# Three chunks of W2 made at other places in TensorE's order

**Profile.** How to read it: one execution, slowest core, us unless ns; L and a number is a source line. 1 busy time by engine, 2 the same in 40 slices (tenths; PEclk the granted TensorE clock), 3 DMA queues, 4 the chain that set the end, 5 groups by cost and what they waited for, 6 DMA issues and landing times.

```text
span 132.9 us, 2115 instructions; the slowest of 8 cores (130.1 to 132.9 us)
## 1 busy us (share of the span) xinstructions
PE 119.9 (90%) x799; PEld 82.7 (62%) x799; DVE 100.9 (76%) x252; ACT 40.1 (30%) x73; POOL 10.6 (8%) x20
## 2 busy tenths in 40 slices
PE   6619999999999999999999889989999999999560
PEld 6517858586848585858677456554855588756340
DVE  3079946994599999995462788979999999836842
ACT  1259941454800411112550048015750011000000
POOL 7887000000000000000000000000000000000000
PEclk9955899999999999999999999999999999999995
DMA  3899999999969999999999999999999999999964
GB/s 98 195 310 337 337 290 320 353 363 321 348 242 330 313 318 297 291 394 343 321 340 350 303 350 358 353 326 335 375 343 335 343 358 335 338 344 295 390 239 158
DMA packets 8703, 42.15 MB, mean 317 GB/s; under 512 B 979, under 2 KB 979, under 8 KB 4726
## 3 DMA queue, kind: packets, MB, share of 16 engines
q1 hardware_dynamic: 8496, 41.95, 93.3%
q10 hardware_dynamic: 198, 0.08, 0.3%
HBM read 39.93 MB, written 2.10 MB: 316 GB/s over the span
## 4 chain that ended last, share of the span: by engine, by line
PE 85%; DMA 6%; DVE 4%; issue 1%; ACT 0%; DVEq 0%; SPq 0%
PE ps L317 18%; PE ps L408 17%; PE ps L321 16%; PE ps L318 16%; DMA w_raw<-in_w 6%; PE ps L437 3%; PE ps L438 3%; PE ps L465 2%; DVE xt L797 2%; PE ps L398 2%; PE ps L352 2%; PE ps L416 1%; PE ps L355 1%; PE ps L492 1%; PE ps L358 1%
## 5 line engine op out<-in xcount | busy, mean ns | idle before, releaser
L317 PE MATMUL ps<-xs_hi,w_hi 128*128 128x512 f32 x60 | 25.1, 418 | 0.0
L753 DVE SCALAR_TENSOR_TENSOR products<-w_ring,h_rows 128x512 f32<-128x512 f32 x40 | 24.7, 682 | 0.0
L321 PE MATMUL ps<-xs_hi,w_lo 128*128 128x512 f32 x60 | 23.5, 391 | 0.0
L318 PE MATMUL ps<-xs_lo,w_hi 128*128 128x512 f32 x60 | 23.4, 390 | 0.0
L317 PEld LDWEIGHTS ps<-xs_hi,w_hi 128*128 128x128 f32 x60 | 11.2, 187 | 8.9 <-issue 5.3
L408 PE MATMUL ps<-w_ring,hidden 128*32 128x256 f32 (+2 forms) x232 | 16.5, 406 | 0.0
L317 PE MATMUL ps<-x_hi,down_hi 128*128 128x512 f32 x32 | 13.0, 407 | 0.0
L321 PEld LDWEIGHTS ps<-xs_hi,w_lo 128*128 128x128 f32 x60 | 11.3, 188 | 2.5
L318 PEld LDWEIGHTS ps<-xs_lo,w_hi 128*128 128x128 f32 x60 | 11.3, 188 | 2.2 <-issue 0.2
L321 PE MATMUL ps<-x_hi,down_lo 128*128 128x512 f32 x32 | 12.5, 391 | 0.0
L318 PE MATMUL ps<-x_lo,down_hi 128*128 128x512 f32 x32 | 12.5, 390 | 0.0
(11 more groups left out here) (118 smaller groups left out, 168.7 us busy)
## 6 DMA issues: line engine op xcount, KB each, us to landing
w_ring<-in_w SPq DMA_DIRECT2D x21, 1024.0 KB, 14.4
late_ring<-in_w SPq DMA_DIRECT2D x5, 1024.0 KB, 18.0
w_sb<-in_w SPq DMA_DIRECT2D x3, 1024.0 KB, 13.9
w_raw<-in_w SPq DMA_DIRECT2D x3, 1024.0 KB, 12.1
xt<-in_x SPq DMA_DIRECT2D x4, 512.0 KB, 9.8
out<-xt SPq DMA_DIRECT2D x8, 256.0 KB, 3.0
w_raw<-in_w SPq DMA_DIRECT2D x2, 512.0 KB, 8.7
w_raw<-in_base_down SPq DMA_DIRECT2D x1, 1024.0 KB, 10.6
```

Of the source, the lines that this page charges most:

```text
L317: pe.matmul(bank, w[0], m[0], start=start, stop=False)
L318: pe.matmul(bank, w[0], m[1], start=False, stop=False)
L321: return pe.matmul(bank, w[1], m[0], start=False, stop=stop)
L753: dve.scalar_tensor_tensor(out=products[:, summed[0] % NB], in0=homes[HOME[slot]][:, g * DIM:(g + 1) * DIM], scalar=1.0, in1=h_rows[:, b], ...
```

**Old kernel.**

| what | us |
|---|---|
| median of 3 runs | 135.55 (135.11 to 135.62) |
| the profiled execution's own time | 134.65 |
| its span, slowest core (core 1) | 132.9 |
| spans of the 8 cores | 130.1 to 132.9 |
| TensorE matmul busy | 119.9 (90%) |
| VectorE busy | 100.9 (76%) |
| ScalarE busy | 40.1 (30%) |
| main DMA queue, share of 16 engines | 93.3% |
| opening bias matmul of a piece, at 78.17 | 0.38, the next matmul starts 0.31 after it |
| the chunk before the last: issued, and from issue to landing | 100.3, 22.8 |

**Computes.**

```python
# L0, then x = x + L0
ys = cond * scale;  d = rsqrt((ys*ys) @ (W*W) + EPS)
x = x + einsum('bsi,io->bso', x * ys[:, None, :], W) * d[:, None, :]
# L1, then x = x + L1 + x  (the block itself returns x + out)
h = gelu(layernorm(cond) @ W1 + bias1);  w = h @ W2 + bias2      # W2: 512 x 16384
a1, b1, a2, b2 = [t.reshape(B, 512, 8) for t in split(w, 4)]
u   = einsum('btd,bdr->btr', x, a2)
mid = gelu(x @ base_down + einsum('btr,blr->btl', u, b2))
v   = einsum('blr,btl->btr', b1, mid)
out = mid @ base_up.T + einsum('bkr,btr->btk', a1, v)
x = x + (x + out)
```

**Modification.** Three places in TensorE's list are altered, and nothing on another engine. The ninth chunk (the first of B2's second half, with its bias matmul) is made ahead of the first four corrections instead of behind them. The thirteenth chunk (B1's first, with its bias matmul) is made between the sixth and the seventh correction instead of behind the eighth. The twenty-third chunk (the first of A1's last piece, with its bias matmul) is made ahead of `out_corr` 4 and 5, the products of A1's second piece, instead of behind them. The order of the chunks among themselves and the order of their loads are the same.

```diff
--- before.py
+++ after.py
@@ -545,16 +545,18 @@
             generate_next(1)
             to_rank(0, 0, x1_hi, x1_lo)
             to_rank(0, 1, x1_hi, x1_lo)
-            generate_next(2)
+            generate_next(3)
             for q in range(4):
                 mid_corr(*MID_ORDER[q])
-            generate_next(2)
+            generate_next(1)
             out_base_step(0)
             generate_next(2)
             out_base_step(1)
-            for q in range(4, NB * NT):
+            for q in (4, 5):
                 mid_corr(*MID_ORDER[q])
             generate_next(1)
+            for q in (6, 7):
+                mid_corr(*MID_ORDER[q])
             out_base_step(2)
             out_base_step(3)
             generate_next(1)
@@ -570,10 +572,10 @@
             generate_next(5)
             for n in range(NT):
                 out_corr(n)
-            generate_next(1)
+            generate_next(2)
             for n in range(NT, NT + NB):
                 out_corr(n)
-            generate_next(2)
+            generate_next(1)
             for n in range(NT + NB, NT * NB):
                 out_corr(n)
 
```

**Estimate beforehand.** TensorE, almost never idle from 77 us on except in waits for VectorE, was taken as the bound; 1.5 us gained, less 0.2 us for stores and core differences, gave 134.25 us, range 133.6 to 135.1.

**Effect.** The kernel now needs 1.0% less time.

| | before | after |
|---|---|---|
| median of 4 runs, us | 135.33 (134.75 to 135.62) | 134.03 (133.65 to 135.17) |
| ratio, 95% interval | | 0.9895 [0.9868, 0.9923] |
| the profiled execution's own time, us | 134.65 | 134.05 |
| spans of the 8 cores, us | 130.1 to 132.9 | 130.4 to 132.3 |

Ratios leave out executions in which one half of the chip ran slower (here the one of 135.17 us after), medians don't. The changed kernel was 1.3 us faster in this comparison.

The account below looks back on a forecast made before the run.

Parts of the forecast that it names:

- First corrections: Ninth chunk ahead of the first corrections, in a 1.06 us wait: corrections 0.3 us later, no gain, rather 0.1 us lost.
- Sixth and seventh correction: Some 0.6 us of waiting at these corrections is filled; with the 0.1 us lost earlier, 0.5 us is left.
- The end: Wait of 1.45 us ahead of A1's fifth product takes in the twenty-third chunk; TensorE ends its last chunk 1.2 us sooner.
- The sum: All gains together, the last chunk ending at about 126.1 instead of 127.7 us: 1.5 us, before 0.2 us off.
- The landings: Last quarter of W2 lands at 125.8 us; 0.2 us off as stores share the DMA with last loads and cores differ.
- way to the slower side: Late ninth chunk delays VectorE's list by 0.3 us, waits refill, last landing slips: 135.9 us; chance of slower 0.04.

**Why the prediction was right, and what it left too small.**

The main cause of the gain is that TensorE's chain got 1.5 us shorter, nearly all of it at the end, where a chunk of W2 was moved into a wait for VectorE. On cores that wait for no load, the time from the last product of rank (the matmuls for `u`) to the seventh product of A1 fell from 54.77 to 53.25 us. With two late loads of W2 cut to 16 of their 128 rows, so that no core waited for one, the changed kernel had 0.9876 [0.9825, 0.9927] of the time of the kernel before, and the old order with the same cut 0.9971 [0.9941, 1.0001]. The forecast was 134.25 us, 1.3 us below the median it started from; 134.03 us was measured, a ratio of 0.9895 [0.9868, 0.9923].

The hit is in part luck. Measured again, the same kernel took 135.76 us, outside the range of 133.6 to 135.1 us, and 0.9992 [0.9954, 1.003] of the time before. TensorE's chain was shorter in both traces (53.25 and 53.47 us on a core whose loads were there or nearly so, against 54.77 us); whether the time shows it depended on when the last loads landed.

Step by step:

- **First corrections: no gain, a loss of 0.1 us.** This held. The prediction let the ninth chunk, moved ahead of the first corrections, delay them by 0.3 us and gain nothing. The chunk with its bias matmul outlasts the wait of 1.06 us, and the corrections start 0.19 us later; the first base step of the output needs a low half that VectorE makes from them and that moves with them, and it now waits 1.09 us. The wait went from one place to the next, and the loss is about 0.15 us.
- **Sixth and seventh correction: 0.5 us with that loss taken off.** The thirteenth chunk, moved between these corrections, was to fill a wait of 0.6 us. The fifth correction to the third base step fell by 0.51 us, and with the loss above 0.4 us is left (17.95 us from the last product of rank to the third base step before, 17.56 us after). The bound was the right one, the end of the low half that the step reads. The size was 0.1 us too large, as the step begins 0.15 us behind that end (91.19 + 0.69 = 91.88 us, and the matmul at 92.03 us). With the ninth and the thirteenth chunk moved, and the twenty-third left where it was, the kernel had 1.001 [0.9983, 1.0036] of the time before, so this gain was not seen in the time.
- **The end: 1.2 us.** The twenty-third chunk went into the wait of 1.45 us ahead of the fifth product of A1. The fifth to the seventh product fell from 3.66 to 2.54 us, 1.12 us, where no load was waited for. That is what the chunk had cost behind the fifth product: 0.25 us from its bias matmul to the next start, and 1.95 - 1.08 = 0.87 us for a chunk.
- **The sum.** Its terms give 0.5 + 1.2 = 1.7 us, or 1.6 us by the last chunk's end (127.7 to 126.1 us); it says 1.5 us, and the 0.1 us between has no source. The chain got 1.52 us shorter.
- **The landings: 0.2 us taken off, for the stores and the spread of the cores.** This is the step that was mis-sized. It went by the last landing of one core, 125.8 us, which just met the need. The landings differ between cores and executions. When the changed kernel was measured again, the slowest core in the trace waited 2.54 us for the twenty-third chunk, and its last quarter landed at 100.4 + 26.8 = 127.2 us. That core had been three microseconds ahead of the latest one at the last product of rank (71.60 and 74.55 us). With only the twenty-third chunk moved, the kernel had 0.9983 [0.994, 1.0026] and 0.9964 [0.9929, 0.9999] of the time of before, on two chips. So the landings can take the whole gain, and not 0.2 us of it.

The low clock is part of that price. After the wait of 2.54 us the granted clock was 0.51 for the next 3.12 us, the 1.2 GHz level, where it had been 1.00. A chunk took 1.93 us instead of 1.08 us, and two products 1.22 us instead of 0.73 us. The Trainium skill tells of the same in "TensorE: Matmul & The Clock Gate", section "HAM oscillation — how this bites in real kernels": there a wait for a DMA puts TensorE back to the low clock, and the next stretch of matmuls starts at it. By that rule a late load costs more than its wait, and the trace agrees: about 1.3 us more here, (1.93 - 1.08) + (1.22 - 0.73). It is not so behind each wait: in the trace with only the twenty-third chunk moved, core 2 waited 2.47 us for the same load, and its clock stayed at 1.00.

The prediction's way to the slower side was that the late ninth chunk delays VectorE's list by 0.3 us, that the later waits fill again, and that the last landing slips. The delay was 0.12 us at the issue of the chunk before the last, and the later waits did not fill again. Late landings did come, but without making the kernel slower than before beyond the interval.

Open stays why the landings were early enough in the first comparison (the latest at 126.6 us in its trace, 126.5 us in that of the kernel before) and later when it was measured again (127.4 us); each trace is one execution. Nor was it tried whether the change itself moves the landings; its loads and their order are those of before. How much sooner landings would give the kernel before is open up to 0.6%, by the interval of 0.9971 [0.9941, 1.0001].

**What to carry to other kernels.**

Work that is moved into a wait is worth at most the smaller of the wait and the work's own time, and it is worth nothing if the next thing that the engine waits for can't come sooner. So follow the chain one wait further before counting: here filling a wait of 1.06 us lost about 0.15 us, as the next input came no sooner, and filling one of 1.45 us gained 1.12 us.

Where loads keep the DMA busy to the end (here 93 to 94% over the whole span), work out for every core when its last loads land against when the shortened chain will want them, and take the spread between cores as part of the range. An earlier place for a chunk also makes everything behind it wait for that chunk's load.

**What the runs showed of the hardware.**

- Halving the rows of two loads from 8 KB to 4 KB did not bring the loads behind them in sooner: the DMA stayed at nine tenths or more while 163 and 219 GB/s passed in two neighbouring fortieths of the span instead of some 330, and the number of packets stayed at 8703. Loading 16 of 128 rows did: 8479 packets, and the latest landing with the change at 102.5 + 22.1 = 124.6 us instead of 127.4 us.
- The length of a wait alone did not say whether the clock fell. Behind a wait of 2.54 us, after a chunk that had itself waited 0.54 us, the granted clock was 0.51. Behind one of 2.47 us, with only the twenty-third chunk moved, it stayed at 1.00. And with the whole change and two loads of halved rows, core 3 waited only 0.79, 0.72 and 0.97 us, each time for a load and with work between, and then ran at 0.53 for 3 us (two stretches, up to the end of the third wait and behind it: us, busy time of PE, PEld, DVE, ACT and POOL, granted TensorE clock, DMA share, GB/s):

```profile
116.00:123.43 7.43, 4.95 (x95) 3.08 (x87) 4.03 (x8) 0.00 (x0) 0.00 (x0) 1.00 0.99 312
123.43:126.40 2.97, 2.97 (x38) 1.94 (x42) 0.38 (x1) 0.00 (x0) 0.00 (x0) 0.53 0.67 252
```
- The cores differ by 3 to 4 us in when they reach the last product of rank (70.6 to 74.6 us in one execution), and the core that is behind there is not always the one that ends last. The last landings follow only in part: in the trace of the changed kernel the last quarter took 23.6 us from issue to landing on core 2, which was last there, and 26.0 us on core 4, which was first.
